# Five value pieces, one read of forty expert numbers, and the last gathers ahead of the last sums

## The edit

The values are split in five pieces (tiles 0 to 3, then each tile alone) and not in four (0 to 3, 4 and 5, 6, 7). In the pass of head 7 with 10 groups, all 40 expert numbers are read ahead of the transposes and not 20 there and 20 ahead of the sixth mix. The second row transposes and row scalings of head 0 go from the end of their pass into the q and k projection of the next pass, in another PSUM bank. ScalarE rounds the last `wo` during the scores of the last pass. GpSimd issues all last gathers ahead of both last sums.

```diff
-        PIECES = [slice(0, GT), slice(GT, TB - 2), slice(TB - 2, TB - 1), slice(TB - 1, TB)]
+        PIECES = [slice(0, GT)] + [slice(t, t + 1) for t in range(GT, TB)]
...
-        def rows_bank(g):
-            return bank_of(pair[0], 0) if g == 0 else bank_of(turn, 1)
+        def rows_bank(h, b, g):
+            if g == 0:
+                return bank_of(pair[0], 0)
+            return bank_of(turn, 1) if groups(h, b) else bank_of(ctxp, 0)
...
+        def rows_follow(h, b):
+            return 0 <= h < SH and not groups(h, b)
... GpSimd, at the end
                 split_o_lo(H - 1)
                 gather(H - 2, 0, 1)
-                pool.wait_ge(gathered2[0], 16 * TB * (H - 1))
-                merge_outputs(0)
                 gather(H - 2, 1, 1)
-                pool.wait_ge(gathered2[1], 16 * TB * (H - 1))
-                merge_outputs(1)
+                for b in range(B):
+                    pool.wait_ge(gathered2[b], 16 * TB * (H - 1))
+                    merge_outputs(b)
... TensorE, project
                         elif i == 1:
-                            need(pe, rows_done, 4 * min(p, B * SH))
+                            need(pe, rows_done, 4 * min(p, B * SH) - (2 if rows_follow(*divmod(p - 1, B)) else 0))
+                        elif i == 2 and rows_follow(*divmod(p - 1, B)):
+                            rows_turn(*divmod(p - 1, B), 1)
... TensorE, scores, t == 0
+                        need(pe, rows_done, 4 * min(p, B * SH))
... TensorE, mix
-                            e = experts[k % NGB2 * GS + j]
+                            e = experts[k * GS + j]
... TensorE, a pass
                         if mine:
                             experts = experts_of(mine[:NGB2])
+                            if len(mine) > NGB2:
+                                experts += experts_of(mine[NGB2:])
...
                         for k, G in enumerate(mine):
-                            if k == NGB2:
-                                experts = experts_of(mine[NGB2:])
                             mix(h, b, k, G, experts)
...
-                        if not mine and h < SH:
-                            rows_turn(h, b, 1)
... ScalarE, a pass
-                            if t == TB - 3:
+                            if t == GT:
                                 split_values(h, b, 1)
+                            if t == GT + 1:
+                                split_values(h, b, 2)
+                            if (h, b) == (H - 1, 1) and t < PC:
+                                round_o(h, t)
...
                             if u == LAG + 1:
-                                split_values(h, b, 2)
+                                split_values(h, b, 3)
                             if u - ROUND_FROM in range(PC):
-                                if h == H - 1:
-                                    round_o(h - 1 + b, u - ROUND_FROM)
-                                elif b == 1:
+                                if b == 1 and h < H - 1:
                                     round_v(h + 1, u - ROUND_FROM)
-                                elif h > 0:
+                                elif b == 0 and h > 0:
                                     round_o(h - 1, u - ROUND_FROM)
... VectorE, project
+                        if i == 1 and rows_follow(*divmod(h * B + b - 1, B)):
+                            scaled_rows(*divmod(h * B + b - 1, B), 1)
... VectorE, a pass
-                            if (kind, t) == ("scores", TB - 2):
+                            if (kind, t) == ("scores", GT + 1):
                                 split_values(h, b, 1)
+                            if (kind, t) == ("scores", TB - 1):
+                                split_values(h, b, 2)
...
-                        if not mine and h < SH:
-                            scaled_rows(h, b, 1)
```

More of the change, by code:

```diff
@@ L1058, in rows_turn @@
                     for j in range(GT):
-                        last = nc.tensor.transpose(rows_bank(g)[:, j * P:(j + 1) * P],
+                        last = nc.tensor.transpose(rows_bank(h, b, g)[:, j * P:(j + 1) * P],
                                                    ctxT[:, (g * GT + j) * P:(g * GT + j + 1) * P], ident[:, :])
@@ L1305, in _ @@
                             if u == TB:
-                                split_values(h, b, 3)
+                                split_values(h, b, 4)
                             if mine and u in EARLY:
@@ L1405, in scaled_rows @@
                         nc.vector.tensor_tensor(rows[:, tiles, s, :],
-                                                rows_bank(g).rearrange("p (t n) -> p t n", n=P),
+                                                rows_bank(h, b, g).rearrange("p (t n) -> p t n", n=P),
                                                 gate_rows[:, s, tiles].unsqueeze(2).to_broadcast([P, GT, P]),
```

## What the kernel has to compute

```python
y   = einsum('bnh,boh->bno', x, W[subject]) + bias[subject]
q   = einsum('bsd,hpd->bhsp', y, q_w);  k = einsum('bsd,hpd->bhsp', y, k_w)
xv  = einsum('bsd,hedp->bshep', y, v_w)            # 8 experts for each head
v   = einsum('bshep,bshe->bhsp', xv, gate_v)       # gate: two of eight are not zero
att = softmax(einsum('bhqp,bhkp->bhqk', q, k) / sqrt(128))
ctx = einsum('bhqk,bhkp->bqhp', att, v)
out = einsum('bshep,hepd->bsd', ctx[..., None, :] * gate_o[..., None], o_w)
x   = x + out
...                                                # then a second, feed-forward block
```

## Where the time went without the edit

| | |
|---|---|
| median of 3 runs | 1420.09 us (1414.88 to 1422.22) |
| profiled execution | 1415.45 us, span of its trace 1413.7 us |
| mean granted clock of TensorE | 0.961 |
| TensorE (PE) busy | 1308.1 us, 93% |
| VectorE (DVE) busy | 986.0 us, 70% |
| ScalarE (ACT) busy | 676.1 us, 48% |
| GpSimd (POOL) busy | 753.7 us, 53% |

### Its profile

One profiled execution on the slowest core, in us unless ns is written; L12 is line 12 of the kernel. 1 busy time (PEld: TensorE's weight loads), 2 busy tenths in 40 slices (PEclk: granted clock), 3 DMA queues, 4 the chain that ended last, 5 costly groups with the idle time before them and its releaser, 6 DMA issues. The chain is left out here.

```text
span 1413.7 us, 19835 instructions
## 1 busy us (share of the span) xinstructions
PE 1308.1 (93%) x6922; PEld 1087.6 (77%) x6922; DVE 986.0 (70%) x1997; ACT 676.1 (48%) x1337; POOL 753.7 (53%) x631
## 2 busy tenths in 40 slices
PE   8149999999999999999999999999999899659898
PEld 7138787888888888888888888888888887557788
DVE  4967676767676777777676767676868577469852
ACT  4004363636364646454555545454646445235442
POOL 3400414223666677566757685767486887853400
PEclk9669999999999999999999999999999999877999
DMA  6232011221554456354726372637263953220000
GB/s 171 63 105 81 31 38 53 78 95 59 151 125 107 101 139 165 67 132 107 190 42 170 70 196 36 178 62 201 38 168 83 269 83 62 30 71 1 16 16 31
DMA packets 166373, 137.14 MB, mean 97 GB/s; under 512 B 12644, under 2 KB 161412, under 8 KB 166276
## 3 DMA queue, kind: packets, MB, share of 16 engines
q1 hardware_dynamic: 126852, 91.81, 21.1%
q0 software_dynamic: 39424, 44.07, 17.5%
HBM read 74.98 MB, written 60.82 MB: 96 GB/s over the span
## 5 line engine op out<-in xcount | busy, mean ns | idle before, releaser
L901 POOL DMA_INDIRECT acc<-out_sorted,slot x224 | 347.9, 1553 | 66.4 <-issue 63.8
L1343 DVE SCALAR_TENSOR_TENSOR part_v<-pair,gates_v,part_v 128x128 f32<-128x128 f32 x768 | 216.8, 343 | 140.8 <-ACT part_v L1191 140.8
L887 POOL DMA_INDIRECT ctx_sorted<-rows,slot x224 | 218.3, 975 | 152.7 <-DVE rows L1405 87.1
L1191 ACT ACTIVATE part_v<-pair,gates_v 128x128 f32<-128x128 f32 x256 | 81.8, 364 | 280.5 <-PE pair L980 280.5
L1369 DVE TENSOR_TENSOR attnT_lo<-turn,attnT_hi 128x512 fp32r<-128x512 f32 x256 | 174.3, 688 | 59.4 <-ACT attnT_hi L1215 57.6
L1215 ACT ACTIVATE attnT_hi<-turn 128x512 fp32r<-128x512 f32 x256 | 151.6, 599 | 76.6 <-PE turn L1023 74.1
L980 PE MATMUL pair<-wv_lo,yT_hi 128*128 128x512 f32 x512 | 162.3, 398 | 0.0
L980 PE MATMUL pair<-wv_hi,yT_hi 128*128 128x512 f32 x512 | 161.9, 397 | 0.0
L980 PE MATMUL pair<-wv_hi,yT_lo 128*128 128x512 f32 x512 | 161.0, 395 | 0.0
L1023 PEld LDWEIGHTS turn<-ident,attn 128*128 128x128 f32 x1024 | 124.3, 140 | 47.1 <-DVE attnT_lo L1369 19.6
L1023 PE MATMUL turn<-ident,attn 128*128 128x128 f32 x1024 | 152.3, 274 | 6.7 <-DVE attnT_lo L1369 5.8
(11 more groups left out here) (287 smaller groups left out, 2937.8 us busy)
## 6 DMA issues: line engine op xcount, KB each, us to landing
out_sorted<-attn SPq DMA_DIRECT2D x70, 512.0 KB, 5.7
sorted_ctx<-ctx_sorted SPq DMA_DIRECT2D x70, 256.0 KB, 4.1
raw<-in_L_ffn_v_w_dram SPq DMA_DIRECT2D x16, 512.0 KB, 5.4
raw<-in_L_ffn_o_w_dram SPq DMA_DIRECT2D x8, 1024.0 KB, 9.5
ctx_sorted<-zeros SPq DMA_DIRECT2D x2, 2560.0 KB, 12.9
ctx_sorted<-rows,slot POOLq DMA_INDIRECT x224
acc<-out_sorted,slot POOLq DMA_INDIRECT x224, 3.8
acc<-in_x_dram SPq DMA_DIRECT2D x4, 512.0 KB, 5.2
```

The source lines that it names most:

```text
L887: nc.gpsimd.indirect_dma_start(out=ctx_sorted[h % 2], out_offset=bass.IndirectOffsetOnAxis(ap=slot[:, s, h, b * TB + t:b * TB + t + 1], ax ...
L901: nc.gpsimd.indirect_dma_start(out=acc[:, n, :], out_offset=None, in_=out_sorted[h % 2], in_offset=bass.IndirectOffsetOnAxis(ap=slot[:, s, ...
L1191: nc.scalar.activation(part_v[:, n % RING, e, :], value_banks(t)[:, e * P:(e + 1) * P], ACT.Copy, scale=gates_v[:, n, h, e:e + 1]).then_in ...
L1343: ins = nc.vector.scalar_tensor_tensor(out=part_v[:, n % RING, j, :], in0=value_banks(t)[:, e * P:(e + 1) * P], scalar=gates_v[:, n, h, e: ...
```

## Expected

TensorE was taken to bound the kernel through the seven sorted heads and the last, GpSimd to set the end behind 1180 us. Gains of 4 + 1.4 + 0.4 + 2.8, about 8.5 us, gave 1412 us, range 1404 to 1420.

## Measured

The edit saved 0.53% of the run time.

| | before | after |
|---|---|---|
| median | 1418.06 us (9 runs, 1414.41 to 1422.22) | 1410.66 us (9 runs, 1408.42 to 1411.36) |
| profiled execution, its span | 1415.45, 1413.7 us | 1410.40, 1408.6 us |
| PE / DVE / ACT / POOL busy | 1308.1 / 986.0 / 676.1 / 753.7 us | 1306.7 / 987.0 / 677.1 / 752.4 us |
| last wait of GpSimd for the next to last `wo_hi` ends at | 1085.71 us | 1083.26 us |
| last pass starts at (PE) | 1123.96 us | 1121.18 us |

The ratio is 0.9947, interval 0.9934 to 0.996: the kernel is 7.4 us faster by the medians, 0.5%. Busy times hardly moved, so it is waits that went. The times of the kernel before are spread over 8 us, and its profiled execution is one of its shorter ones, so the two traces differ by 5.1 us only; no trace shows where the other 2.3 us are.

The account below looks back on a forecast made before the run.

Parts of the forecast that it names:

- The tail term: End of the first block: sums without a break, TensorE's stall 9.3 us in place of 11.1, last row 2.8 us earlier.
- The 0.4 us for the rounding: Last pass: TensorE's 0.4 us wait on attnT_lo goes, as the rounding of wo leaves the busy stretch.
- The expert numbers, about 4 us: Reading forty numbers ahead of the transposes removes TensorE's 3.5 us wait before a mix; with the lower clock after it, about 4.
- The row transposes of head 0: TensorE's waits of 0.7 us for each of head 0's two late row transposes go, 1.4 us in all.
- The fifth value piece: Adds a small operation to VectorE and ScalarE in each of 16 passes, none of which TensorE waits for.
- The strongest way to the other side: Forty reads not hidden, the sums' longer early stall moves the tail some 4 us later; nothing won, about 1423 us.

## Afterwards

### Why the kernel became 7.4 us faster, and where the forecast was right and wrong

The forecast was 1412 us, from four gains of about 4, 1.4, 0.4 and 2.8 us. 1410.66 us was measured, against 1418.06. The direction was right, and the size was partly luck: the largest term was wrong, two others were too small, and the forecast was taken from a time before of 1420.09 us, the median of three runs, 2 us above that of nine. Up to the start of the second block the two traces differ by 6.9 us: 2.5 ahead of the long pass of head 7 (nearly all of it head 0), 0.3 from that pass, 4.1 from the last pass; the forecast had 8.5.

**The main cause is the tail of the first block, which GpSimd sets up to its first sums.** From its last long wait, at about 1085 us, GpSimd gathers, splits `wo`, gathers and sums nearly without a break until the second block starts. This took 162.5 us before and 158.1 us after, and 158.3 us with only the early rounding of the last `wo` and the gathers ahead of the sums. That pair alone made the kernel 5.1 us faster (ratio 0.9964, 0.995 to 0.9978). The traces rank it first, with 4.1 of the 6.9 us; the times do not, as the row transposes of head 0 alone gave 5.8 us (3.5 to 8.1), and the two intervals overlap. The two edits of the pair need each other. With early rounding alone the last pass was 1.1 us longer: the first sums began earlier, but ran into the rate at which TensorE makes parts, and eight gathers of 1.85 us still stood between the sums. With the order alone it was 1.5 us shorter: GpSimd had first waited 5.2 us for the rounding. Together they are worth 3.3 us in the trace: the one stall of TensorE is 6.9 us where it was 11.1, and behind it both engines run to the end with no batch of gathers between. In that last part it is TensorE that sets the pace: it makes a row of parts in 2.8 us, GpSimd sums one in 2.4, and GpSimd waited seven times, 2.9 us in all, for the next row.

**The tail term** said 2.8 us, plus 0.4 for the rounding that leaves the busy stretch; the last pass became 4.1 us shorter. The mechanism was right, though the sums do not run without a break, as was said, but wait 2.9 us for parts. The stall of TensorE was put at 9.3 us and is 6.9. It begins 2.1 us later in the pass than was said, since TensorE gets one output of 1.4 us further ahead than was counted and begins the outputs 0.6 us later, and it ends 0.3 us earlier. The forecast's own steps give 2.5 us and not 2.8: TensorE ended its outputs at 1239.7 us before, and with 1.8 us less of a stall that is 1237.9 and not 1237.6. The 0.3 us may be the 0.4 of the rounding, counted twice. The 0.4 us for the rounding had the wrong sign. TensorE's wait in that place grew from 0.4 to 1.25 us, since these waits come from VectorE's `val_lo` subtraction, which is slow while GpSimd splits `wo` or `wv`; moving the rounding moved the split, and the subtraction went from 1.15 to 2.04 us there.

**The expert numbers, about 4 us, are the step that failed.** It was forecast that the gap of 3.5 us, where TensorE read the second twenty numbers between two mixes, goes and stays away when all forty are read ahead of the transposes. It went, and the forty reads are indeed hidden at the new place. But the gap had covered the loads of sorted rows: three waits for them, 4.1 us in all, took its place, and the pass became 0.3 us shorter. With this part alone the waits were 3.4 us, and the time was not clearly different (ratio 0.9987, 0.997 to 1.0004). With a fourth load buffer added to this part the waits went too, and that pass was 4.7 us shorter than before, but the time stayed the same (ratio 1.0008, 0.999 to 1.0026): ahead of its outputs TensorE lost 6.1 us in the last pass, to a wait of 4.3 us (0.4 before) behind a VectorE subtraction that GpSimd's split held up, and to a granted clock of 0.50 behind the wait. There is also a fault in adding this term to that of the tail. In the kernel before GpSimd waits 2.9 us ahead of the last split for a rounding that follows TensorE, and what TensorE gained in the long pass could still reach the end: with the numbers alone it did, 0.9 us. With the early rounding that wait is gone, and the stretch of GpSimd was 158.1 and 158.3 us with all of the change and with the tail pair alone, though TensorE began the last pass 37.9 and 37.3 us into it. That a gain of TensorE between 1085 us and its stall would then only lengthen the stall follows from this, but no run tried it.

**The row transposes of head 0 were right, but too small.** The forecast took the two named waits of 0.7 us, 1.4 us in all. The traces show 1.2 us for each boundary, and GpSimd's last long wait ends 2.45 us earlier than in the trace before, with this part alone too (1.4 to 2.7 us earlier, when all six traces without this part are taken). The named wait is counted from the modelled end of the matmul before it; from issue to issue the hole was 0.85 us (the last matmul issued at 154.28 us, at a step of 0.23, the transpose at 155.36), and a slower restart behind the transposes and a short hitch before the second projection went with it. This gain reaches the end because all of it lies ahead of GpSimd's stretch. Alone this part made the kernel 5.8 us faster (3.5 to 8.1), of which the boundaries show 2.3; the rest stays open.

**The fifth value piece** was said to cost nothing, and the passes 4 to 14, where it is the only part of the change that acts, took 756.5 us before and 756.4 after. It was not run alone.

**The strongest way to the other side** had forty reads sticking out and a later tail, for a time near 1423 us. Neither came.

**What stays open: the second block.** Its code is untouched, and it took 165.5 us in the trace before and 167.3 after. In the other traces it took 167.2 to 167.5 us wherever the order of the sums or the rounding was changed, and with four buffers, and 169.2 and 169.4 us with the row transposes alone or the numbers alone. The same work at a mean granted clock of 0.87 and 0.86:

```profile
1248.20:1413.70 165.50, 146.25 (x792) 126.11 (x792) 112.86 (x192) 74.62 (x122) 37.39 (x26) 0.87 0.09 29
```

```profile
1246.80:1416.10 169.30, 149.14 (x792) 126.41 (x792) 113.23 (x192) 74.25 (x122) 37.34 (x26) 0.86 0.09 28
```

(the stretch of block 2 in the trace before, then with the numbers at once alone: length, busy time of PE, PEld, DVE, ACT and POOL, granted clock, DMA share, GB/s). PE is busy for the same 792 matmuls 2.9 us longer. Where the slower clock falls in the block differs from trace to trace, and the block's length by up to 4 us. This is of the size of what is being measured. The 50 runs of the kernel before spread from 1412 to 1423 us, and their times go with the mean granted clock of the run: the 20 at 0.958 or less have a median of 1420.2 us, the 12 at 0.961 or more one of 1414.4. The changed kernel's nine runs are at 0.959 to 0.964, so a part of the 7.4 us may be the clock; whether the change raises the clock or its runs happened upon it is not shown. In the traces the second block takes 1.8 us off the 6.9 again, which leaves 5.1. Both kernels with the whole new tail have runs within 3 us, where early rounding alone has 4.5 and the new order alone 4.0 us; why is open.

### What to carry to other kernels

Before counting an engine's waits, find from which moment on another engine works back to back to the end. Ahead of that moment a wait of the busiest engine counts in full; behind it, it counts only as far as the other engine still waits for the busiest one, and taking a wait away there can bring it back under another name. A gap may hide the next wait: ask which transfer was in flight during it. Two edits of one serial chain are to be tried together as well as alone, since one can be the condition for the other.

### What the runs showed of the hardware

A VectorE subtraction of two SBUF tiles (`val_lo`, 128x128) took 0.28 us alone, and 1.15, 2.04, 2.57 and 5.09 us while GpSimd ran its own subtractions of SBUF tiles. The `attnT_lo` subtraction, with one input in PSUM, took 0.67 to 0.69 us throughout. The Trainium skill, page "SBUF — State Buffer", section "Who interferes with whom", says that a VectorE instruction with two SBUF inputs contends with a GpSimd instruction that reads SBUF, and that one with at most one SBUF input, outside the two-port modes, does not; by that rule, the traces agree. The 5.09 us span three GpSimd instructions, not one: VectorE's ended, at 1168.26 us, only when GpSimd's run had ended, at 1168.10 us.

The reads of 20 or of 40 expert numbers cost TensorE nothing that the traces show where matmuls and waits stand ahead of them, and 3.4 to 5.1 us between two mixes.
